# Sparse-and-local attention heads: second weight halves computed in two pieces, and two chains of small VectorE steps interleaved

**Trace summary.** How to read it: one execution, slowest core, us unless ns; L and a number is a source line. 1 busy time by engine, 2 the same in 40 slices (tenths; PEclk the granted TensorE clock), 3 DMA queues, 4 the chain that set the end, 5 groups by cost and what they waited for, 6 DMA issues and landing times. The chain is left out here.

```text
span 1553.8 us, 27460 instructions
## 1 busy us (share of the span) xinstructions
PE 1350.4 (87%) x9166; PEld 1004.6 (65%) x9166; DVE 987.2 (64%) x3022; ACT 884.2 (57%) x2570; POOL 488.4 (31%) x856
## 2 busy tenths in 40 slices
PE   2599999999999895896789999798799898899889
PEld 1488888889889783695444444486455675445467
DVE  4699999999999514435468996323257345777241
ACT  2288888888888601421457778441675423557631
POOL 3244444444444122344330000344012341123343
PEclk9799999999999997997969999998899798789899
DMA  4010010010000002100000000001100100000000
GB/s 172 4 32 16 16 30 15 15 30 15 15 31 2 1 0 86 69 0 7 1 1 2 2 2 2 1 1 40 58 1 2 41 1 7 2 2 3 2 1 28
DMA packets 20355, 29.51 MB, mean 19 GB/s; under 512 B 3984, under 2 KB 17056, under 8 KB 19872
## 3 DMA queue, kind: packets, MB, share of 16 engines
q1 hardware_dynamic: 20256, 28.23, 5.6%
HBM read 26.91 MB, written 1.05 MB: 18 GB/s over the span
## 5 line engine op out<-in xcount | busy, mean ns | idle before, releaser
L2108 ACT ACTIVATE arena<-ps 128x512 f32<-128x512 f32 (+3 forms) x384 | 184.4, 582 | 57.6 <-PE ps L1842 57.3
L1961 DVE TENSOR_REDUCE btlow<-ps 128x1 f32<-128x512 f32 x256 | 159.4, 684 | 43.8 <-PE ps L1833 43.7
L753 ACT ACTIVATE h_probs<-h_probs,h_recip 128x256 f32<-128x256 f32 (+1 forms) x256 | 107.8, 468 | 36.8 <-DVE h_recip L632 33.0
L683 POOL TENSOR_TENSOR xn<-xn,h_cross 128x128 f32<-128x128 f32 x128 | 65.5, 511 | 196.9 <-DVE h_cross L615 196.9
L613 DVE SCALAR_TENSOR_TENSOR xn<-h_qkv,h_rs,arena 128x128 f32<-128x128 f32 x256 | 107.9, 422 | 2.3 <-POOL h_rs L690 2.3
L690 POOL TENSOR_TENSOR h_rs<-h_ms,a_power 128x2 f32<-128x2 f32 x128 | 90.7, 709 | 10.0
L538 PE MATMUL ps<-ident,h_probs 128*128 128x128 f32 x432 | 72.4, 283 | 19.1 <-ACT h_probs L753 18.2
L1833 PE MATMUL ps<-btst 48*128 48x512 f32 x256 | 82.2, 465 | 3.0 <-ACT btst L2071 0.8
L519 PE MATMUL ps<-a_wh,xl 128*128 128x384 f32 x256 | 83.4, 407 | 0.9 <-PEq L285 0.9
L744 ACT ACTIVATE xn<-h_qkv 128x128 f32<-128x128 f32 x256 | 78.7, 324 | 4.6 <-DVE h_qkv L604 4.6
L727 ACT ACTIVATE h_probs<-ps,h_negmax 128x256 f32<-128x256 f32 (+1 forms) x128 | 58.9, 460 | 34.1 <-DVE xn L645 33.4
(11 more groups left out here) (412 smaller groups left out, 3642.3 us busy)
## 6 DMA issues: line engine op xcount, KB each, us to landing
a_w<-in_wqkv SPq DMA_DIRECT2D x16, 384.0 KB, 3.1
a_bias<-in_bqkv SPq DMA_DIRECT2D x16, 192.0 KB, 3.3
a_wo<-in_wo SPq DMA_DIRECT2D x1, 2048.0 KB, 11.8
f_raw<-in_w_gu SPq DMA_DIRECT2D x4, 512.0 KB, 9.9
i_gu<-in_wq_gu SPq DMA_DIRECT2D x1, 1408.0 KB, 6.1
arena<-in_b_win SPq DMA_DIRECT2D x1, 1280.0 KB, 6.5
x<-in_x SPq DMA_DIRECT2D x1, 1024.0 KB, 5.3
a_mask<-in_mask_a SPq DMA_DIRECT2D x1, 1024.0 KB, 8.7
```

Of the source, the lines that this page charges most:

```text
L753: ins = nc.scalar.activation(probs[:, m % 2, c0:c1], probs[:, m % 2, c0:c1], ACT.Copy, scale=recip[:, m % 2, j:j + 1])
L1961: nc.vector.tensor_reduce(tops[:, h, t, c:c + 1], scores, AX.X, ALU.max).then_inc(piece_read, 1)
L2108: nc.scalar.activation(probs[b % PROBS][:, e, c0:BANK], ps[:, bank_of("st", i), c0:BANK], ACT.Exp, scale=float(DH) ** -0.5).then_inc(exp_r ...
```

**Old kernel.**

| what | value |
|---|---|
| time, median of 3 runs | 1556.89 us (1555.49 to 1557.96) |
| the profiled execution | 1555.36 us, span 1553.8 us |
| head loop, about 61.7 to 525.0 us of the span | 463.3 us |
| busy in that stretch: TensorE | 435.1 us |
| VectorE | 436.4 us |
| ScalarE | 391.8 us |
| GpSimd | 207.0 us |
| granted TensorE clock in that stretch | 1.00 |

**Task.**

```python
q = apply_rope(rmsnorm((hidden_states @ Wq + bq)...heads, qn_w), pos)
lk, lv = ...                      # local keys (normed, rotated) and values
ck, cv = ...                      # 256 compressed keys and values, one per 4 rows
sc = where(causal, q @ ck.T * scale, NEG)
tv, ti = top_k(sc, 8);  sel = tv > NEG / 2
e = exp(tv - max(tv)) * sel
ctx_sparse = (e / maximum(e.sum(-1), 1e-9)) @ cv[ti]
pl = softmax(where(window_mask, q @ lk_window.T * scale, NEG))
ctx_local = pl @ lv_window
out = ((ctx_sparse + ctx_local) * 0.5).reshape(S, 16 * 128) @ Wo + bo
```

**Patch.** The low part of a head's weights is computed in two instructions, one for each half of the contraction (k = 0 in the step of the split, k = 1 one step later); the semaphore counts K = 2 for each head. VectorE's high part moves from the end of its step to the place after the pick. VectorE's two chains are laid into each other: local maximum, safe sums, top 8, reciprocal, negated maximum, marking, where it was safe sums, reciprocal, local maximum, top 8, negated maximum, marking.

```diff
+        def late_splits(n, pair, first, last):
+            return splits(n - 1, pair, first, last) if n else None
...
-                    sp.wait_ge(split_ready, 2 * pair - 1 + s)
+                    sp.wait_ge(split_ready, (2 * pair - 1 + s) * K)
...
-                            pe.wait_ge(split_ready, pair * 2 + n // T + 1)
+                            pe.wait_ge(split_ready, (pair * 2 + n // T + 1) * K)
...
                                                        accum_out=sums[:, m % 2, 1:2]).then_inc(picked, 1)
-                        dve.wait_ge(picked, i - 3)
-                        nc.vector.tensor_scalar(sums[:, m % 2, :], sums[:, m % 2, :], 1e-9, 2.0, ALU.max, ALU.mult).then_inc(sums_ready, 1)
-                        dve.wait_ge(sums_ready, i - 3)
-                        nc.vector.reciprocal(recip[:, m % 2, :], sums[:, m % 2, :]).then_inc(recip_ready, 1)
+                    if splits(n, pair, first, last):
+                        split_high(*splits(n, pair, first, last))
                     m = n - 3
                     if live(m, first, last):
...
                         dve.wait_ge(scores_done, i - 2)
                         nc.vector.tensor_reduce(negmax[:, m % 2, 0:1], ps[:, bank, lo:SPARSE], AX.X, ALU.max, negate=True)
+                    if live(n - 4, first, last):
+                        dve.wait_ge(picked, i - 3)
+                        nc.vector.tensor_scalar(sums[:, n % 2, :], sums[:, n % 2, :], 1e-9, 2.0, ALU.max, ALU.mult).then_inc(sums_ready, 1)
+                    if live(m, first, last):
                         nc.vector.max(tops[:, m % 2, :], ps[:, bank, SPARSE:hi]).then_inc(tops_ready, 1)
+                    if live(n - 4, first, last):
+                        dve.wait_ge(sums_ready, i - 3)
+                        nc.vector.reciprocal(recip[:, n % 2, :], sums[:, n % 2, :]).then_inc(recip_ready, 1)
+                    if live(m, first, last):
                         dve.wait_ge(tops_ready, i - 2)
                         nc.vector.tensor_scalar(negmax[:, m % 2, 1:2], tops[:, m % 2, 0:1], -1.0, -MASKED * 1e-10,
                                                 ALU.mult, ALU.min)
                         nc.vector.match_replace(...).then_inc(stats_ready, 1)
-                    if splits(n, pair, first, last):
-                        split_high(*splits(n, pair, first, last))
...
-            def split_low(s, pair):
+            def split_low(k, s, pair):
                 pool.wait_ge(high_ready, pair * 2 + s + 1)
-                nc.gpsimd.tensor_tensor(wp[1][:, s], w[:, s], wp[0][:, s].bitcast(F32), ALU.subtract).then_inc(split_ready, 1)
+                nc.gpsimd.tensor_tensor(wp[1][:, s, k], w[:, s, k], wp[0][:, s, k].bitcast(F32), ALU.subtract).then_inc(split_ready, 1)
...
                     if splits(n, pair, first, last):
-                        split_low(*splits(n, pair, first, last))
+                        split_low(0, *splits(n, pair, first, last))
+                    if late_splits(n, pair, first, last):
+                        split_low(1, *late_splits(n, pair, first, last))
```

More of the change, by code:

```diff
@@ L386, in _ @@
             dve.wait_ge(high_ready, 1)
-            nc.vector.tensor_tensor(wp[1][:, 0], w_heads[:, 0], wp[0][:, 0].bitcast(F32), ALU.subtract).then_inc(split_ready, 1)
+            nc.vector.tensor_tensor(wp[1][:, 0], w_heads[:, 0], wp[0][:, 0].bitcast(F32), ALU.subtract).then_inc(split_ready, K)
             dve.wait_ge(logits_ready, 1)
```

**Effect.** The edit cost 3.5% of the run time.

The changed kernel takes 1610.28 us (median; 1607.65 to 1612.03) against 1557.01 us for the kernel before: a ratio of 1.035, 95% interval 1.0334 to 1.0366, so 3.5% slower. The profiled execution took 1612.03 us with a span of 1610.3 us.

What follows compares the result with a forecast made beforehand. The prediction took the head loop as bound by nearly full TensorE and VectorE and, after the change, a ring of scores, reciprocal, scaling and turn. 1557 + 76 - 12 = 1621 us, 8 in 10 between 1585 and 1655.

Steps and rivals of the forecast that it cites:

- The delay of one turn: Head loop: the reciprocal behind the local maximum makes TensorE turn probabilities at about 258.5 instead of 257.69, 0.8 us late.
- One reading beside it: Kernel before, head loop: TensorE turns the scaled result at 257.69, right behind its projection; no size given.
- The ring's sum: Head loop: the late turn delays the next scores in every step, 0.6 us in the mean; 127 steps make +76 us.
- the smaller share of tiles with one compressed block: Head loop: shorter top 8 and scores landing before VectorE asks; 0.5 us taken there instead of 0.8.
- The halved low parts: GpSimd's rotation add comes sooner, which can return TensorE's wait for it, 11.9 us; counted as -12 us.
- The hidden hand-overs on VectorE: Head loop: the interleaving hides three dependent waits on VectorE, worth at most about 0.2 us a step.
- The other side: Rival: scores done before VectorE arrives, ScalarE has room; 0.15 us a step and 12 us won, about 1526 us; faster 0.06.
- The total: Whole kernel: 1557 + 76 - 12 = 1621 us; slower 0.92.

**Why the prediction was right on the direction and the mechanism, and which of its sizes were off.**

The kernel became 3.5% slower because the interleaving closed a ring through three engines. VectorE's reciprocal, which needs nothing of the step's scores, came to stand behind the local maximum, which waits for them. ScalarE scales with the reciprocal, TensorE turns the scaled probabilities, and TensorE's program has the next scores behind that turn. So, from step to step, the scores waited for the reciprocal, and the next reciprocal for those scores. TensorE's wait for the scaling rose from 18.2 to 71.7 us, VectorE's wait for the scores from 6.8 to 119.0 us. With the interleaving alone, the low halves computed in one piece as before, the kernel took 1620.66 us against 1553.92 us.

Three further runs show it. With the two chains apart again, and the low halves still in pieces, the kernel took 1535.17 us instead of 1610.28. With the reciprocal alone moved still further back, behind the marking, it took 1676.71 us, though VectorE waited for the scores as before (123.1 us): the time follows the reciprocal's place. With VectorE's new order left as it is and TensorE's scores put ahead of the turn, it took 1515.08 us: with the ring opened nothing of the loss is left. How much of that time is won by the interleaving and how much by TensorE's order was not measured apart.

Point by point:

- The delay of one turn. The forecast was that, on a tile with a wide top 8, the turn starts 1.92 us after the scores end (1.12 to the start of the scaling, 0.80 of scaling). In the trace after, the scores end at 283.33 us, the scaling starts at 284.30 and the turn at 285.26: 1.93 us. The path held, in the forecast's order; that the sum agrees to 0.01 us is luck, as the scaling starts 0.97 us after the scores (0.15 less than forecast) and the turn 0.96 us after that (0.16 more). One reading beside it was wrong: in the kernel before the turn does not stand right behind the projection, the turn of queries and keys (257.47 us, 0.38 long) lies between; no term hangs on it.
- The ring's sum. Forecast: 0.6 us a step, 76 us. The interleaving alone measured 66.7 us. The size for a plain step was fair (0.66 us in the mean of the six steps, of a head's eight, that no split delays), but it was charged to all 127 steps; in the two steps around a split it came to 0.41 and -0.40 us, since the kernel before was already waiting there, for the split. The reason given for the smaller share of tiles with one compressed block, that their scores land before VectorE asks for them, failed: VectorE waited for the scores in 124 of 128 steps, all but the first four.
- The halved low parts. Forecast: 12 us, TensorE's wait for GpSimd's rotation add. That wait did fall, from 11.9 to 0.6 us, but not because GpSimd came free sooner: in the kernel before the rotation add always waited for VectorE's rotation (196.9 us in 128 steps), and in the step of a split it began at 249.57 us, 0.87 us after the low half had ended. The low half stretches VectorE's rotation instead: an instruction of 0.34 us took 1.66 us beside the whole half and, with the chains apart, 0.50 us beside a piece. Without the ring the pieces won 18.8 us (1553.92 to 1535.17). Inside the ring they won about 10 us: 10.4 from time to time (1620.66 to 1610.28), 13.4 if each loss is taken against the kernel before as measured with it (66.7 and 53.3 us). On the steps of the trace it is 0.72 us a head against 1.56. Part of what they free is waited away again. So the 12 us came near by luck.
- The hidden hand-overs on VectorE. Forecast: the interleaving hides at most 0.2 us a step. With the ring open, the stretch from the pick to the marking fell from 1.48 to 1.01 us on tiles of the same widths, 0.47 us. This step of the reasoning missed by more than half; it was no term of the sum and did not matter here, as the ring left VectorE idle 119 us.
- The other side, 1526 us, asked that the scores be done before VectorE gets to them in most steps. VectorE waited for them in 124 of 128 steps. What it describes is close to what the kernel does once TensorE computes the scores first (1515 us).
- The total. 64 us were forecast and 53 measured, 11 us less. With each loss taken against the kernel before as measured with it (1557.01 us beside the whole change, 1553.92 beside the interleaving alone), 9.3 us of that are the ring (76 against 66.7), which was charged to the split steps too, and 1.4 us the pieces (12 against 13.4).

The Trainium skill's page "SBUF — State Buffer", section "Who interferes with whom", says that a VectorE instruction with two SBUF inputs contends with a GpSimd instruction that reads SBUF, over a shared pair of ports that is an exclusive lock, and that issue order decides which of the two blocks. The trace agrees: in the kernel before GpSimd's subtraction, begun at 246.88 us, ends at 248.70, and the rotation that began at 247.18, after it, ends at 248.84.

**What to carry to other kernels.**

Before an instruction is moved behind a wait in an engine's stream, follow its result round: if it reaches, through other engines' program order, the very thing that is waited for, the move closes a ring, and each step then costs the whole ring however little each engine has to do. Filling latency on one engine is safe only with work whose inputs are already there; or the ring is to be opened at another place, here by one change of order on TensorE (1610 to 1515 us). And gains around one stall don't add: price each on the steps where its wait is bare.

**What the runs showed of the hardware.**

What a small VectorE instruction costs directly behind the instruction whose result it needs differs from case to case. The safe sums (128x2) take 304 ns in the mean directly behind the pick, and 159 ns with the local maximum between, and then the top 8, which doesn't need them, starts 0.06 us after them (283.71 and 283.77 us). The reciprocal went from 166 to 147 ns only, and the negated maximum takes 154 ns both directly behind the top 8 that it needs and with the reciprocal between. Ahead of each of the three, 4.4 us of idle time are gone. Groups by line, first of the kernel before, then of the kernel after:

```profile
L630 DVE TENSOR_SCALAR h_sums<-h_sums 128x2 f32<-128x2 f32 x128 | 38.9, 304 | 4.4
...
L632 DVE RECIPROCAL h_recip<-h_sums 128x2 f32<-128x2 f32 x128 | 21.3, 166 | 4.4
...
L643 DVE TENSOR_SCALAR h_negmax<-h_tops 128x1 f32<-128x1 f32 x128 | 19.7, 154 | 4.4
```

```profile
L645 DVE TENSOR_SCALAR h_sums<-h_sums 128x2 f32<-128x2 f32 x128 | 20.3, 159 | 0.0
...
L657 DVE TENSOR_SCALAR h_negmax<-h_tops 128x1 f32<-128x1 f32 x128 | 19.7, 154 | 0.0
L652 DVE RECIPROCAL h_recip<-h_sums 128x2 f32<-128x2 f32 x128 | 18.8, 147 | 0.0
```

Together these rows hold 34 us (13.2 idle and 21.1 busy) of the 60 us or so that 0.47 us in each of 128 steps would make; where the rest lies was not taken apart.
